# The last attention unit of each layer: the extra TensorE work issued in quarters, a third tile projected in it, and the weight load moved

**Trace summary.** How to read it: one execution, slowest core, us unless ns; L and a number is a source line. 1 busy time by engine, 2 the same in 40 slices (tenths; PEclk the granted TensorE clock), 3 DMA queues, 4 the chain that set the end, 5 groups by cost and what they waited for, 6 DMA issues and landing times. The chain is left out here.

```text
span 997.7 us, 17816 instructions
## 1 busy us (share of the span) xinstructions
PE 888.9 (89%) x5086; PEld 462.6 (46%) x5086; DVE 741.8 (74%) x1819; ACT 479.3 (48%) x702; POOL 299.8 (30%) x456
## 2 busy tenths in 40 slices
PE   5988999999999987979989479999999999588895
PEld 3652333333334553635545223433343334467775
DVE  6759999898995558274467898898988875567664
ACT  2531666665666433122024405666666666265442
POOL 1330222222122106453714511221122223044355
PEclk9985999999999989899999758999999999899998
DMA  8496555225500061000001542100111000000001
GB/s 300 118 207 88 54 66 64 38 36 58 64 1 1 4 245 42 1 0 1 0 1 40 119 79 42 35 21 29 41 40 40 1 2 1 1 0 1 22 22 43
DMA packets 44631, 49.12 MB, mean 49 GB/s; under 512 B 8208, under 2 KB 38048, under 8 KB 44320
## 3 DMA queue, kind: packets, MB, share of 16 engines
q1 hardware_dynamic: 44576, 48.41, 23.1%
HBM read 35.66 MB, written 12.33 MB: 48 GB/s over the span
## 5 line engine op out<-in xcount | busy, mean ns | idle before, releaser
L965 ACT ACTIVATE shared<-ps 128x1024 f32<-128x1024 f32 (+3 forms) x384 | 297.3, 811 | 174.8 <-PE ps L660 172.7
L644 PE MATMUL ps<-ks_a,qs_a 96*128 96x512 bf16 (+3 forms) x768 | 233.2, 354 | 23.8 <-DVE mraw L1182 9.8
L1182 DVE TENSOR_REDUCE mraw<-ps 128x1 f32<-128x512 f32 (+2 forms) x352 | 227.7, 681 | 14.4 <-PE ps L644 6.3
L1499 POOL TENSOR_SCALAR_AFFINE_SELECT shared<-shared 128x256 f32<-128x256 f32 x256 | 102.9, 408 | 424.6 <-ACT shared L965 421.4
L660 PE MATMUL ps<-qs_a,ks_a 99*128 99x512 bf16 (+3 forms) x768 | 180.8, 329 | 1.2 <-ACT shared L965 0.8
L678 PE MATMUL ps<-shared,vbuf 128*32 128x512 f32 (+3 forms) x1536 | 163.2, 498 | 1.2 <-POOL shared L1499 0.5
L644 PEld LDWEIGHTS ps<-ks_a,qs_a 96*128 96x128 bf16 x768 | 68.8, 100 | 201.7 <-DVE mraw L1182 96.1
L1179 DVE CUSTOM_DVE_ANT_0 ps<-ps,causal 128x384 f32<-128x384 f32 (+1 forms) x256 | 152.4, 652 | 6.1 <-PE ps L644 3.8
L751 PE MATMUL ps<-hT,qs_a 128*128 128x512 f32 x192 | 93.0, 635 | 12.5 <-DVE shared L1369 12.5
L660 PEld LDWEIGHTS ps<-qs_a,ks_a 99*128 99x128 bf16 x768 | 64.7, 98 | 66.3 <-ACT shared L965 40.3
L755 PE MATMUL ps<-hp,gu1r 128*128 128x512 f32 x256 | 65.4, 412 | 14.4 <-DVE qs_a L1421 7.2
(11 more groups left out here) (166 smaller groups left out, 1126.5 us busy)
## 6 DMA issues: line engine op xcount, KB each, us to landing
qs_a<-q_parts SPq DMA_DIRECT2D x96, 128.0 KB, 3.9
ks_a<-k_parts SPq DMA_DIRECT2D x48, 128.0 KB, 5.6
q_parts<-shared SPq DMA_DIRECT2D x16, 192.0 KB, 2.8
q_parts<-attn_a SPq DMA_DIRECT2D x16, 192.0 KB, 2.8
xres<-in_x SPq DMA_DIRECT2D x4, 512.0 KB, 8.3
ks_a<-in_guT SPq DMA_DIRECT2D x1, 2048.0 KB, 11.4
out<-xres SPq DMA_DIRECT2D x4, 512.0 KB, 3.0
k_parts<-shared SPq DMA_DIRECT2D x4, 384.0 KB, 7.3
```

The source lines that it names most:

```text
L644: mm = pe.matmul(ps[:, bank, n * j:n * (j + 1)], qs[0:M_ROW, slot, half, h, P * q:P * (q + 1)], ks[0:M_ROW, slot, 0 if L else h, at:at + n ...
L965: act.activation(prob[:, k % RING, 2 * pair:2 * pair + 2, 0:TILE - off], ps[:, 4 + 2 * pair:6 + 2 * pair, 0:TILE - off], ACT.Exp).then_inc ...
L1182: dve.tensor_reduce(mraw[:, int(kind == "tail"), heads[0]:heads[-1] + 1, half * KT + q], ps[:, bank, 0:m * len(heads)].rearrange("p (h k) ...
L1499: pool.affine_select(out=v, in_=v, compare_op=ALU.is_ge, fill=0.0, base=0, pattern=[[0, 2], [1, P]], channel_multiplier=-1).then_inc(s["dg ...
```

**Old kernel.**

| | before |
|---|---|
| median of 3 runs (lowest to highest) | 999.28 us (995.91 to 1004.02) |
| profiled execution: its own time, span | 999.46 us, 997.7 us |
| mean granted TensorE clock | 0.934 of full |
| PE busy (TensorE matmuls) | 888.9 us (89%) |
| DVE busy (VectorE) | 741.8 us (74%) |
| ACT busy (ScalarE) | 479.3 us (48%) |
| POOL busy (GpSimd) | 299.8 us (30%) |

**Computes.**

```python
def attention(x, w_qkv, w_out):                     # layer 0; layer 1: rope, 4 kv heads
    q, k, v = heads(x @ w_qkv)                      # 16 heads of 16, 1024 tokens, batch 2
    scores = einsum('bhqd,bhkd->bhqk', q / 4, k)
    attn = softmax(where(causal, scores, NEG))
    return einsum('bhqk,bkhd->bqhd', attn, v).reshape(b, s, 256) @ w_out

def ffn0(x):                                        # hidden 704, int weights, zero point 128
    return qlinear(silu(qlinear(x, gate)) * qlinear(x, up), down)

def ffn1(x):                                        # hidden 1024, ternary weights
    gate, up = split(x @ ternary(w_gate_up).T)
    return rms_norm(silu(gate) * up) @ ternary(w_proj).T

for L in (0, 1):
    sa, ca, ga, sb, cb, gb = silu(c[L]) @ wmod[L]   # ga and gb are kept at least 0.25 in size
    x = x + ga * attention[L](layernorm(x) * (1 + ca) + sa)
    x = x + gb * ffn[L](layernorm(x) * (1 + cb) + sb)
```

**Patch.** Both layers share this code. The turns and projections of the last unit are issued in halves and quarters between the parts of a step (`LAST_FILL`) instead of in one block behind a step. Tile 2 (the first half of batch 1, complete once the last unit's first half is divided) is turned at step 10 and projected among the last values, ahead of the barrier. Layer 1's modulation vectors move from steps 5 to 9 to steps 0 and 1. The outputs of the last unit are always turned in bank 1, and the features of tile 0 for the feed-forward in banks 4 and 5. Layer 0's feed-forward weights are loaded once the unit before has released its buffers, and converted on VectorE at step 10. The statistics of tile 3 move behind the third or fourth product of the feed-forward, and layer 1's low half of the first hidden tile ahead of the statistics of tile 2. Buffer offsets and some index changes are left out here.

```diff
 NGATE = 2 * CH * B
-MOD_AT = {5: (0, 3), 6: (3, 6), 7: (6, 8), 8: (8, 10), 9: (10, 12)}
+MOD_AT = [(0, 0), (0, 1), (0, 2), (1, 0), (1, 1), (1, 2)]
...
 EARLY = NTILE // B
-O_TURN_AT, O_COPY_AT, O_MUL_AT = {1: 0, 5: 1}, {2: 0, 6: 1}, {3: 0, 7: 1}
+OWN_UNIT = EARLY + 1
+O_COPY_AT, O_MUL_AT = {2: 0, 6: 1, 10: 2}, {4: 0, 8: 1}
+LAST_FILL = {(1, 1): ("turn", 0, (0,)), (1, 2): ("turn", 0, (1,)),
+             (3, 1): ("mul", 0, (0,)), (3, 2): ("mul", 0, (1,)), (4, 1): ("mul", 0, (2,)), (4, 2): ("mul", 0, (3,)),
+             (5, 1): ("turn", 1, (0,)), (5, 2): ("turn", 1, (1,)),
+             (7, 1): ("mul", 1, (0,)), (7, 2): ("mul", 1, (1,)), (8, 1): ("mul", 1, (2,)), (8, 2): ("mul", 1, (3,)),
+             (10, 1): ("turn", 2, (0,)), (10, 2): ("turn", 2, (1,))}
 LOOPS = (UNITS - 2) // SLOTS
...
 def ring_bank(before, n):
+    if isinstance(before, int) and before == uses_before(UNITS - 1):
+        return 1
     return 1 + ((before if isinstance(before, int) else NTASK - 1) + n) % BANKS
...
 DOWN_AT = 2
+def turn_bank(ph, n):
+    if ph == "f" and n == 0:
+        return 4
+    return 2 if ph == "o" and n < OWN_UNIT else 0
...
                     rows_out(i + 1, (i + 1) % SLOTS)
-                barrier(sp, 1 + L)
-                if L == 0:
-                    for i, w in enumerate((gateT, upT)):
-                        sp.dma_start(graw[:, :, i, :], chunks(w)).then_inc(ffn_in, 16)
+                if L == 0:
+                    sp.wait_ge(s["pv"], NSTEP * (UNITS - 1) + RING)
+                    for k in range(CH):
+                        for i, w in enumerate((gateT, upT)):
+                            sp.dma_start(graw[k][:, i, :], chunks(w)[:, k]).then_inc(ffn_in, 16)
                     sp.dma_start(draw, chunks(downT)).then_inc(ffn_in, 16)
                     sp.dma_start(sdb[:, 0, :], s_down).then_inc(ffn_in, 16)
+                barrier(sp, 1 + L)
+                if L == 0:
                     sp.dma_start(raw1[:, 0:8, :].rearrange("p (k c) n -> p k (c n)", k=CH), chunks(guT)).then_inc(raw_in, 16)
...
-            def turn(s, ph, n, src):
+            def turn(s, ph, n, src, chunks=range(CH)):
+                first = turn_bank(ph, n)
+                for c in chunks:
+                    if c == 0:
+                        turn_ready(s, ph, n)
+                    for k in range(KT):
+                        mm = pe.transpose(ps[:, first + c, P * k:P * (k + 1)], src(n, k)[:, P * c:P * (c + 1)], ident[:, :])
+                    if c == CH - 1:
+                        mm.then_inc(s[ph + "_tr"], 1)
+            def turn_ready(s, ph, n):
...
                     pe.wait_ge(s[ph + "_xn"], n + 1)
-                first = 2 if ph == "o" and n < EARLY else 0
-                if first:
+                if ph == "o" and n < OWN_UNIT:
                     if n:
...
                     pe.wait_ge(s[ph + "_hT"], CH * n)
-                elif ph == "f":
-                    pe.wait_ge(s["o_hT"], CH * NTILE)
                 if ph == "p" and n == 0 and s is S[1]:
...
                     pe.wait_ge(t_scale, TERN_BY_TILE * (n - 1))
-                for c in range(CH):
-                    for k in range(KT):
-                        mm = pe.transpose(ps[:, first + c, P * k:P * (k + 1)], src(n, k)[:, P * c:P * (c + 1)], ident[:, :])
-                mm.then_inc(s[ph + "_tr"], 1)
             def project(L, n):
...
-                if not (isinstance(before, int) and before + n < BANKS):
+                if isinstance(before, int) and before == uses_before(UNITS - 1) and n:
+                    pe.wait_ge(s["mx_red"], before + n)
+                elif not (isinstance(before, int) and before + n < BANKS):
                     pe.wait_ge(s["mx_red"], before + n + 1 - BANKS)
-                if isinstance(unit, int) and unit == UNITS - 1 and what[0] == "out":
-                    pe.wait_ge(s["y_add"], 2 * EARLY)
+                if isinstance(before, int) and before == uses_before(UNITS - 1) and n == 0 and L == 0:
+                    pe.wait_ge(gate_row, 2)
                 if isinstance(what, int):
...
                                 use_bank(L, unit - what[1], slot, before, n, what)
-                    if L == 0 and last and k in MOD_AT:
-                        pe.wait_ge(s["mx_red"], before + 1)
-                        for what, *which in late_vectors(1)[MOD_AT[k][0]:MOD_AT[k][1]]:
-                            mm = what(*which, 1)
-                        if k == max(MOD_AT):
-                            mm.then_inc(mod_mm, 1)
-                    if last and k in O_TURN_AT:
-                        turn(s, "o", O_TURN_AT[k], lambda n, k: attn[:, KT * n + k, :])
-                    if last and k in O_MUL_AT:
-                        out_project(L, O_MUL_AT[k])
+                        if L == 0 and last and (k, part) in MOD_AT:
+                            if (k, part) == MOD_AT[0]:
+                                pe.wait_ge(s["mx_red"], before)
+                            i = 2 * MOD_AT.index((k, part))
+                            for what, *which in late_vectors(1)[i:i + 2]:
+                                mm = what(*which, 1)
+                            if (k, part) == MOD_AT[-1]:
+                                mm.then_inc(mod_mm, 1)
+                        if L == 0 and last and (k, part) == (3, 0):
+                            gates_turned(1, 1)
+                        if last and (k, part) in LAST_FILL:
+                            what, n, i = LAST_FILL[k, part]
+                            if what == "turn":
+                                turn(s, "o", n, lambda n, k: attn[:, KT * n + k, :], i)
+                            else:
+                                out_project(L, n, i)
                 if last:
...
                         values(L, unit, k)
-                    if L == 0:
-                        gates_turned(1, 1)
+                        q = 2 * (k - NSTEP + PV_LAG)
+                        out_project(L, EARLY, (q, q + 1))
                     use_bank(L, unit, slot, before, QH, ("out", 1))
-            def out_project(L, n):
-                s = S[L]
-                pe.wait_ge(s["o_hT"], CH * (n + 1))
-                pe.wait_ge(wo_ready, (L + 1) * B)
-                for j in range(2):
-                    if n >= 1:
-                        pe.wait_ge(s["y_add"], 2 * (n - 1) + j + 1)
-                    for t in range(2):
-                        for k in range(CH):
-                            mm = pe.matmul(ps[:, (2 if n < EARLY else 6) + j, t * D:(t + 1) * D],
-                                           hT[:, n % 2, k, P * (2 * j + t):P * (2 * j + t + 1)],
-                                           wo[:, L, n // 2, k, :], start=(k == 0), stop=(k == CH - 1))
-                    mm.then_inc(s["y_mm"], 1)
+            def out_project(L, n, quarters=range(4)):
+                s = S[L]
+                for i in quarters:
+                    j, t = i // 2, i % 2
+                    if i == 0:
+                        pe.wait_ge(s["o_hT"], CH * (n + 1))
+                        pe.wait_ge(wo_ready, (L + 1) * B)
+                    for k in range(CH):
+                        mm = pe.matmul(ps[:, (2 if n < OWN_UNIT else 6) + j, t * D:(t + 1) * D],
+                                       hT[:, n % 2, k, P * i:P * (i + 1)],
+                                       wo[:, L, n // 2, k, :], start=(k == 0), stop=(k == CH - 1))
+                    if t == 1:
+                        mm.then_inc(s["y_mm"], 1)
             def gate_up(L, n, c):
...
                     pe.wait_ge(s["gmul"], i - 1)
+                if i == 0:
+                    pe.wait_ge(s["y_add"], 2 * OWN_UNIT)
                 if c == 0:
...
-                turn(s, "o", EARLY, lambda n, k: attn[:, KT * n + k, :])
-                for n in range(EARLY, NTILE):
-                    if n + 1 < NTILE:
-                        turn(s, "o", n + 1, lambda n, k: attn[:, KT * n + k, :])
-                    else:
-                        turn(s, "f", 0, lambda n, k: xn[:, n % 2, k, :])
-                    out_project(L, n)
+                turn(s, "o", OWN_UNIT, lambda n, k: attn[:, KT * n + k, :])
+                turn(s, "f", 0, lambda n, k: xn[:, n % 2, k, :])
+                out_project(L, OWN_UNIT)
                 if L == 0:
...
                 barrier(act, 1 + L)
-                for n in range(EARLY, NTILE):
-                    features(L, "o", n, 0)
+                features(L, "o", OWN_UNIT, 0)
                 features(L, "f", 0, 2)
...
                         normalise(S[L], "f", O_MUL_AT[k - 1])
-                    if L == 0 and last and k == max(MOD_AT) + 1:
+                    if L == 0 and last and k == 2:
                         dve.wait_ge(mod_mm, 3)
...
                         floor_gates(1, 1)
-                if L == 0 and last:
-                    gates_out(1, 1)
+                    if L == 0 and last and k == 3:
+                        gates_out(1, 1)
```

(51 more changed lines are left out.)

**Effect.** The kernel needs nearly the same time, 0.36% less.

| | before | after |
|---|---|---|
| median of 12 runs (lowest to highest) | 999.94 us (995.91 to 1004.34) | 997.01 us (995.96 to 998.64) |
| ratio to before | | 0.9964, 95% interval 0.9947 to 0.9980 |
| span of the profiled execution | 997.7 us | 995.1 us |
| mean granted TensorE clock | 0.934 | 0.939 |
| PE, DVE, ACT, POOL busy | 888.9, 741.8, 479.3, 299.8 us | 889.6, 737.6, 479.3, 299.3 us |

The change makes the kernel 0.36% faster, some 3.6 us (the two medians differ by 2.9 us, the two profiled executions by 2.6), where 11 us were forecast; 997.01 us lies outside the range of 980 to 996.

What follows compares the result with a forecast made beforehand. It took TensorE to set the pace in layer 1's feed-forward and VectorE in a stretch of layer 0's, with layer 0's last unit already full on TensorE. 999.3 - 8.5 (layer 1) - 2.5 (layer 0) = 988.3 us, range 980 to 996.

Steps and rivals of the forecast that it cites:

- Layer 0's last unit: In layer 0's last attention unit, TensorE already busy 9.95 of 10 us: tile 2's move gives back 2.5 of 4.7 us.
- The prediction's own case against itself: Last units bound by TensorE, nothing hides, VectorE's conversion delays the last division: 8 us lost per layer's unit, about 1000 us.
- Half of the tile hides, as quarters keep ScalarE fed: Layer 1's last unit takes in tile 2's turn and projection, 4.7 us; half counted as cost, 2.5 us.
- Layer 1 behind the barrier: Layer 1, first turn behind the barrier to first gate-and-up: 20.1 us shrinks to an estimated 8 us, 12 us less.
- Layer 0 behind the barrier: Layer 0, third gate-and-up estimated 9 us earlier, as the raw load no longer shares its way with feed-forward weights.
- The late statistics of tile 3: Tile 3's statistics moved into the feed-forward: cost 4 us in layer 0, where VectorE sets the pace, 1 us in layer 1.

**Why the prediction was wrong.**

It forecast the direction rightly and the size wrongly: 11 us of gain, of which 3.6 us came. Below, a stretch of the kernel is read from one trace each; a time of a whole kernel "by the ratios" goes over its ratio to the kernel before on the same chip, and is good to 3 or 4 us either way. The main cause is layer 0's last attention unit, which the change lengthens from 38.2 to 46.5 us in the traces, where the prediction allowed 2.5 us. Of these 8.3 us, 4.2 are a fall of TensorE's clock, which the crowded small matmuls of the modulation vectors bring about; the other 4.1 are the moved tile and the finer cut of the work, of which the prediction had 2.5.

- **Layer 0's last unit, forecast +2.5 us, measured +8.3: the step that failed.** The prediction took the moved tile (one turn and one projection, 4.7 us, half of it hidden) as the only load added, and put at nothing that the modulation vectors move from steps 5 to 9 to steps 0 and 1. There 48 matmuls of 2 columns stand close together between scores, and the granted clock is 0.50 from 315 to 325 us, the level of 1.2 GHz; in the kernel before it is 1.00 there. Ahead of the fall the rows show no idle TensorE, but mostly these small matmuls. With the same 48 matmuls spread over steps 0 to 3 the clock stays at 1.00, the unit takes 42.3 us and the kernel is faster than the changed one: 0.9915 of the time before, where the changed kernel has 0.9964, which is 4.9 us (3.3 us between the medians of the runs). "TensorE: Matmul & The Clock Gate" in the Trainium skill, Part 1, says that the clock has two states and that activity releases the throttle. By its two states the trace agrees (1.00 and 0.50); here a stretch that the profile calls 10.00 of 10 us busy had the lower clock all the same, so the busy time did not tell that the clock would stay. The prediction's own case against itself, a unit bound by TensorE in which small pieces delay the steps, was nearer to what came; its other half, VectorE's conversion of the weights holding up the last division, did not come: TensorE's wait for VectorE ahead of the first turn is 0.86 us, and was 0.85.

- **"Half of the tile hides, as quarters keep ScalarE fed", forecast 2.5 us in each layer, measured 4.9 us in layer 1.** With tile 2 left behind the barrier and only tiles 0 and 1 in quarters, layer 1's unit took 35.0 us against 33.3 us with whole projections at the same clock of 1.00. So issuing the turns and projections in halves and quarters, in their new places, saved nothing and cost 1.7 us: 0.61 and 0.37 us are waits of TensorE for ScalarE's copy, and four quarters take 3.96 us from start to start where a whole projection takes 3.55. Tile 2 costs 3.2 us of its 4.7 on top; what hid, 1.5 us, is not far from what the forecast had, but mostly for another reason: its projection fills waits of 0.29 and 0.80 us that TensorE had at the end of the unit. TensorE was busy in 30.7 of the unit's 33.3 us before and ScalarE in 21.4, so there was little room to gain by feeding ScalarE. "Perfetto Trace Analysis" in the Trainium skill, Identifying the Most-Contended Engine, warns that matmul busy time is not a good measure of how near TensorE is to its peak; the trace agrees as far as it goes: in layer 0's unit 9.95 busy us of 10 before and 10.00 after held 74 and 51 matmuls of mixed sizes, at clocks of 1.00 and 0.50.

- **Layer 1 behind the barrier, forecast -12 us, measured -13.9.** Right in mechanism: the first gate-and-up came 20.1 us behind the first turn and now comes 6.2 us behind it. Two parts carry this. With VectorE's order put back (both statistics ahead of the hidden tile) it came after 12.2 us and the kernel took 5.4 us more by the ratios; with tile 2 put back behind the barrier it came after 14.4 us and the kernel took 5.0 us more (7.4 us between the medians for each). The tile is worth more there (8.3 us, in a trace of 1007.25 us where the median run took 1004.45) than its own 4.7 us of work, since a second chain of turn, copy and projection also has waits, and TensorE ran through part of it at half clock. This surplus balanced the unit's overrun, so that layer 1's net gain, 7.8 us, came near the 8.5 us forecast is luck: two errors cancel.

- **Layer 0 behind the barrier, forecast -9 us, measured -7.1.** Near in size, but its reason is less than half of it. The prediction gave the 9 us to the raw weights, which no longer share their way with the feed-forward weights. They do land 11.6 us behind the turn, not 18.3, though ScalarE still waits 8.01 us for them. But with the loads as in the changed kernel and only tile 2 put back behind the barrier, the third gate-and-up came 21.0 us behind the turn, 2.8 us earlier than in the kernel before; the other 4.2 us came with the tile that left this stretch.

- **The late statistics of tile 3, forecast +4 us in layer 0 and +1 us in layer 1, measured +3.2 and at most +1.2.** Right. In layer 0 they left a place where VectorE idles 9.2 us for one where it sets the pace. Computed in that idle time instead, they took the 3.2 us out of that stretch again, and the kernel was 3.3 us faster than the changed one by the ratios (1.8 us between the medians).

With the vectors spread and the statistics in the idle time the kernel takes 0.9879 of the time before, 12 us less: a gain of the forecast size was there, and two misplaced pieces of layer 0 gave 8.5 us of it back (6.8 us between the medians). Still open is which executions of a kernel meet a low clock where such matmuls stand elsewhere: with the vectors at steps 5 and 6 the profiled execution kept the clock at 1.00 through the unit, yet seven of ten runs took some 5 us more than the other three.

**What to carry to other kernels.**

When work is moved into a stretch where one engine is already busy all the time, count most of it (here 3.2 of 4.7 us), let only the waits that it can fill hide it, and count cutting it into pieces as a cost; its gain must come from the chain that it leaves. Look at every piece that a change moves, the small ones too: four dozen matmuls of 2 columns, crowded together, cost 4.2 us by the clock on top of their own length, some 5 us by an estimate from the rows (a pair every 0.22 us). Work taken off a critical chain belongs in an idle stretch of its engine, not in the next busy one.

**What was not expected of the hardware.**

- TensorE's granted clock fell to 0.50 for 10 to 13 us in a stretch without idle time, among matmuls of 2 columns and short scores, and it did so with the vectors crowded at steps 0 and 1 in each of the four traced kernels that had them there; in the three traced kernels that had them spread or at steps 5 and 6 it stayed at 1.00.
- VectorE operations on 128x4 elements took 0.99 and 1.00 us, where the same ones take 0.16 us elsewhere, while GpSimd was busy 4.21 of 6 us. Each of the long ones ended within 0.01 us of the end of a GpSimd operation (395.18 and 395.17, 396.42 and 396.41), as if it had waited for it. That the two engines get in each other's way is argued from this, not shown by a run.
